# A graph layer on one core: drains of the dense pass exchanged for semaphores and a new order

### What is the reference?

```
x = x + gnn(layernorm(x), src, dst)          # x: 50000 x 256, 12500 edges used of the sorted list
x = x + ffn(layernorm(x)[None])[0]           # top half of the rows by a router weight

def gnn(h, row, col, Wq, bq, Wk, bk, Wv, bv, Wo, bo):
    q = (h @ Wq + bq) * scaling;  k = h @ Wk + bk;  v = h @ Wv + bv      # 8 heads of 32
    s = einsum('ehd,ehd->eh', q[row], k[col])
    p = exp(s - segment_max(s, row)[row])
    attn = p / segment_sum(p, row)[row]
    return segment_sum(attn[:, :, None] * v[col], row) @ Wo + bo
```

### Which lines change?

Drains on VectorE between a writer and its reader in the dense pass go. The writer signals a semaphore, the reader waits for it. The copy of the gate moves behind the second bn_stats, one group further ahead; bn_aggr of group j+2 moves ahead of the gain of group j-1; the product behind the scale (`d_shift`) and `d_dots` are put between the additions of `d_x`. `dve.sem_inc(aside, 1)` carries a wait where an instruction would have two.

```diff
             def d_stats(j, jj, q, n=G):
                 dve.wait_ge(d_in[q], jj * 16 + 16)
                 for k in range(n):
-                    dve.bn_stats(st_a[:, k, :], xg[:, q, k, 0:D])
+                    last_ = dve.bn_stats(st_a[:, k, :], xg[:, q, k, 0:D])
+                last_.then_inc(d_sa, 1)
+
+            def d_gate(j, q, n=G, ready=None):
+                if ready is not None:
+
+                    dve.wait_ge(d_sb, ready + 1)
+                dve.tensor_copy(gate[:, q, :, 0:n], gate_n[:, :, ds(j * G, n)])
 
             def d_flags(j, jj, q, u, n=G):
-                dve.tensor_copy(gate[:, q, :, 0:n], gate_n[:, :, ds(j * G, n)])
+
+                dve.wait_ge(d_sa, j + 1)
                 dve.wait_ge(d_hst[u], (j // 2 if isinstance(j, int) else jj * 2 + q // 2) * 16 + 16)
                 dve.tensor_copy(hx[:, u, 0:n, 259], cnt_n[:, ds(j * G, n)])
...
             def d_scale(j, q, u, n=G):
                 dve.wait_ge(d_sd, j + 1)
                 dve.reciprocal(rs[:, u, 0:n], hx[:, u, 0:n, 258])
-                dve.tensor_tensor(sdk[:, q, 0:n], hx[:, u, 0:n, 258], gate[:, q, 1, 0:n], ALU.mult)
-                dve.drain()
+                dve.tensor_tensor(sdk[:, q, 0:n], hx[:, u, 0:n, 258], gate[:, q, 1, 0:n], ALU.mult).then_inc(d_rec, 1)
+
+            def d_shift(j, u, n=G):
+                dve.wait_ge(d_rec, j + 1)
                 dve.scalar_tensor_tensor(nmr[:, u, 0:n], hx[:, u, 0:n, 256], -1.0, rs[:, u, 0:n],
                                          ALU.mult, ALU.mult).then_inc(d_rs, 1)
...
-            def d_second(jj, u, n=G):
+            def d_second(j, jj, u, n=G):
                 dve.wait_ge(d_ust[u], jj * 32 + 16)
+                dve.sem_inc(aside, 1)
                 for k in range(n):
-                    dve.bn_stats(st_b[:, k, :], x1[:, u, k, 0:D])
-                dve.drain()
+                    dve.wait_ge(d_x1, j * G + (k + 1))
+                    last_ = dve.bn_stats(st_b[:, k, :], x1[:, u, k, 0:D])
+                last_.then_inc(d_sb, 1)
+
+            def d_means1(j, u, n=G):
                 for k in range(n):
                     last_ = dve.bn_aggr(nt[:, u, k, 0:2], st_b[:, k, :])
                 last_.then_inc(d_var1, 1)
...
-                dve.tensor_tensor(dot[:, u, 0:n], x1[:, u, 0:n, D + 1], sdk[:, q, 0:n], ALU.mult)
-
-            def d_gain(u, n=G):
+                dve.tensor_tensor(dot[:, u, 0:n], x1[:, u, 0:n, D + 1], sdk[:, q, 0:n], ALU.mult).then_inc(d_inv, 1)
+
+            def d_gain(j, u, n=G):
+                dve.wait_ge(d_inv, j + 1)
                 dve.tensor_scalar(gain[:, u, 0:n], nt[:, u, 0:n, 2], 1.0, None, ALU.add)
                 dve.scalar_tensor_tensor(shift[:, u, 0:n], nt[:, u, 0:n, 0], -1.0, nt[:, u, 0:n, 2],
                                          ALU.mult, ALU.mult).then_inc(d_gs, 1)
-                dve.tensor_tensor(dot[:, u, 0:n], dot[:, u, 0:n], x1[:, u, 0:n, D], ALU.add)
-
-            def d_dots(u, n=G):
+                dve.tensor_tensor(dot[:, u, 0:n], dot[:, u, 0:n], x1[:, u, 0:n, D], ALU.add).then_inc(d_sum2, 1)
+
+            def d_dots(j, u, n=G):
+                dve.wait_ge(d_sum2, j + 1)
                 dve.tensor_tensor(nt[:, u, 0:n, 3], dot[:, u, 0:n], nt[:, u, 0:n, 2], ALU.mult).then_inc(d_dot, 1)
...
                     d_inverse(j - 1, (q + 3) % 4, 1 - u)
                 if ahead:
                     d_flags(j + 2, *nxt, u, ahead)
-                dve.drain()
+                    d_means(j + 2, u, ahead)
                 if not first:
-                    d_gain(1 - u)
-                if ahead:
-                    d_means(u, ahead)
-                dve.drain()
+                    d_gain(j - 1, 1 - u)
+                d_x(j, q, u, first=(isinstance(j, int) and j < 2), which=range(2))
                 if not first:
-                    d_dots(1 - u)
-                d_x(j, q, u, first=(isinstance(j, int) and j < 2), which=range(2))
+                    d_dots(j - 1, 1 - u)
                 if ahead:
                     d_scale(j + 2, (q + 2) % 4, u, ahead)
-                d_x(j, q, u, which=range(2, G))
-                dve.drain()
-                d_second(i * 2 + q // 2, u)
+                d_x(j, q, u, which=range(2, 3))
+                if ahead:
+                    d_shift(j + 2, u, ahead)
+                d_x(j, q, u, which=range(3, G))
+                d_second(j, i * 2 + q // 2, u)
+                if gates:
+                    d_gate(j + 3, (q + 3) % 4, gates, ready=j)
+                else:
+                    dve.wait_ge(d_sb, j + 1)
+                    dve.sem_inc(aside, 1)
+                d_means1(j, u)
```

More of the change, by code:

```diff
@@ L399, in gnn_ffn_kernel @@
         d_dot = sem("d_dot")
+        d_sa = sem("d_sa")
+        d_inv = sem("d_inv")
+        d_sum2 = sem("d_sum2")
+        d_rec = sem("d_rec")
+        d_sb = sem("d_sb")
         d_flags0 = sem("d_flags0")
@@ L1592, in d_stats, with d_means @@
                 for k in range(n):
-                    dve.bn_stats(st_a[:, k, :], xg[:, q, k, 0:D])
+                    last_ = dve.bn_stats(st_a[:, k, :], xg[:, q, k, 0:D])
[4 more added lines that the diff above has]
+                dve.tensor_copy(gate[:, q, :, 0:n], gate_n[:, :, ds(j * G, n)])
             def d_flags(j, jj, q, u, n=G):
-                dve.tensor_copy(gate[:, q, :, 0:n], gate_n[:, :, ds(j * G, n)])
+                dve.wait_ge(d_sa, j + 1)
                 dve.wait_ge(d_hst[u], (j // 2 if isinstance(j, int) else jj * 2 + q // 2) * 16 + 16)
                 dve.tensor_copy(hx[:, u, 0:n, 259], cnt_n[:, ds(j * G, n)])
-            def d_means(u, n=G):
+            def d_means(j, u, n=G):
                 for k in range(n):
@@ L1639, in d_gain, with d_slot @@
                                          ALU.mult, ALU.mult).then_inc(d_gs, 1)
-                dve.tensor_tensor(dot[:, u, 0:n], dot[:, u, 0:n], x1[:, u, 0:n, D], ALU.add)
-            def d_dots(u, n=G):
+                dve.tensor_tensor(dot[:, u, 0:n], dot[:, u, 0:n], x1[:, u, 0:n, D], ALU.add).then_inc(d_sum2, 1)
+            def d_dots(j, u, n=G):
+                dve.wait_ge(d_sum2, j + 1)
                 dve.tensor_tensor(nt[:, u, 0:n, 3], dot[:, u, 0:n], nt[:, u, 0:n, 2], ALU.mult).then_inc(d_dot, 1)
-            def d_slot(i, q, first=False, ahead=G):
+            def d_slot(i, q, first=False, ahead=G, gates=G):
                 j = i * 4 + q
@@ L1676, in _ @@
                 d_stats(u, 0, u)
+                d_gate(u, u)
                 d_flags(u, 0, u, u)
-                dve.drain()
-                d_means(u)
+                d_means(u, u)
                 d_scale(u, u, u)
+                d_shift(u, u)
+            d_gate(2, 2)
             for q in range(4):
@@ L1770, in _ @@
             d_loop(cuts[4], LOOPS)
[L1771 to L1777, removed]
+            d_slot(LOOPS, 0, ahead=1, gates=None)
+            d_slot(LOOPS, 1, ahead=None, gates=None)
+            d_inverse(NGRP - 1, 1, 1)
+            d_gain(NGRP - 1, 1)
+            d_dots(NGRP - 1, 1)
             d_x(NGRP, 2, 0, 1)
-            dve.drain()
-            d_second(NGRP // 2, 0, 1)
+            d_second(NGRP, NGRP // 2, 0, 1)
+            dve.wait_ge(d_sb, NGRP + 1)
+            dve.sem_inc(aside, 1)
+            d_means1(NGRP, 0, 1)
             d_inverse(NGRP, 2, 0, 1)
[L1782 to L1785, removed]
+            d_gain(NGRP, 0, 1)
+            d_dots(NGRP, 0, 1)
             def heads(t):
```

### What did one profiled run look like?

How to read it: one execution, slowest core, us unless ns; L and a number is a source line. 1 busy time by engine, 2 the same in 40 slices (tenths; PEclk the granted TensorE clock), 3 DMA queues, 4 the chain that set the end, 5 groups by cost and what they waited for, 6 DMA issues and landing times.

```text
span 3116.6 us, 55598 instructions
## 1 busy us (share of the span) xinstructions
PE 2462.9 (79%) x14688; PEld 1573.4 (50%) x14688; DVE 2200.7 (71%) x6734; ACT 1772.7 (57%) x3557; POOL 1692.1 (54%) x1929
## 2 busy tenths in 40 slices
PE   0475778686887389999999941089999999999998
PEld 0132556464665244444444420057676666767666
DVE  7898899899998368888888845645555555555554
ACT  0497668585886366777777730055545455454553
POOL 2577167474760347777777740155555555555553
PEclk9998899898998789999999965589999999999999
DMA  2101557475675211111111100011111111111111
GB/s 65 35 1 18 200 188 248 164 246 183 224 245 182 100 33 52 56 55 53 53 54 53 39 24 21 6 40 50 49 48 49 48 50 50 47 48 47 50 50 36
DMA packets 155522, 253.82 MB, mean 81 GB/s; under 512 B 59392, under 2 KB 112196, under 8 KB 155466
## 3 DMA queue, kind: packets, MB, share of 16 engines
q1 hardware_dynamic: 87208, 158.45, 14.6%
q0 software_dynamic: 63840, 91.29, 10.7%
q10 hardware_dynamic: 4418, 3.42, 0.4%
HBM read 113.60 MB, written 162.11 MB: 88 GB/s over the span
## 4 chain that ended last, share of the span: by engine, by line
PE 39%; POOL 18%; issue 17%; DVE 12%; ACT 8%; DMA 3%; DVEq 2%; POOLq 1%; SPq 0%; ACTq 0%
PE half L1261 25%; PE sort_ps L1261 8%; POOL space L641 7%; POOL out L671 3%; POOL norm_t L671 3%; PE sort_ps L1059 3%; ACT space L832 2%; ACT space L810 2%; POOL list L601 2%; PE tp_ps L1270 1%; ACT space L818 1%; DVE space L1593 1%; DMA space<-in_x 1%; DMA list<-pay_blk,idx_blk 1%; DVE space L1625 1%
## 5 line engine op out<-in xcount | busy, mean ns | idle before, releaser
L601 POOL DMA_INDIRECT list<-pay_blk,idx_blk x440 | 464.5, 1056 | 191.9 <-issue 98.6
L1261 PE MATMUL half<-w2s,space 128*128 128x256 f16 x4704 | 536.7, 273 | 0.0
L1088 PE MATMUL half<-wvoe,space 128*128 128x258 f32 x1564 | 430.9, 403 | 122.7 <-ACT space L818 75.2
L1261 PEld LDWEIGHTS half<-w2s,space 128*128 128x128 f16 x4704 | 460.3, 98 | 62.4
L1162 PE MATMUL half<-wqkv_s,space 128*128 128x512 f16 (+1 forms) x1956 | 424.4, 354 | 9.2 <-ACT space L887 7.8
L1088 PEld LDWEIGHTS half<-wvoe,space 128*128 128x128 f32 x1564 | 277.5, 198 | 202.0 <-DVE space L1618 138.3
L725 POOL DMA_INDIRECT out<-space x196 | 195.2, 996 | 226.1 <-DVE space L2223 181.3
L999 ACT ACTIVATE space<-half,b1s 128x512 f16<-128x512 f32 x196 | 134.7, 687 | 297.5 <-PE half L1261 289.3
L641 POOL DMA_INDIRECT space<-hx_t,space x224 | 239.9, 1071 | 84.1 <-issue 59.8
L1261 PE MATMUL half<-space,w1s 128*128 128x512 f16 x1176 | 274.0, 383 | 6.0 <-DVE space L2203 3.9
L717 POOL DMA_INDIRECT space<-out,space x196 | 200.1, 1021 | 133.6 <-issue 133.6
(11 more groups left out here) (508 smaller groups left out, 4970.8 us busy)
## 6 DMA issues: line engine op xcount, KB each, us to landing
hx_t<-space SPq DMA_DIRECT2D x78, 650.0 KB, 3.3
space<-in_x SPq DMA_DIRECT2D x78, 640.0 KB
out<-space SPq DMA_DIRECT2D x78, 640.0 KB
list<-pay_blk,idx_blk POOLq DMA_INDIRECT x440
out<-space POOLq DMA_INDIRECT x308, 2.4
space<-hx_t,space POOLq DMA_INDIRECT x224
space<-out,space POOLq DMA_INDIRECT x196, 2.8
space<-norm_t,space POOLq DMA_INDIRECT x196, 2.3
```

Of the source, the lines that this page charges most:

```text
L601: pool.indirect_dma_start(lists[k % 2], IDX(ap=idx_blk[0:n, u, c:c + 1], axis=0), pay_blk[0:n, u, c:c + 1], None, bounds_check=list_end, o ...
L1088: pe.matmul(ps, ht[:, u, k, c * P:(c + 1) * P], wvoe[:, c, :], start=(c == 0), stop=False)
L1261: last_ = pe.matmul(ps, lhs(a), rhs(b), start=(n == 0), stop=(n == len(steps) - 1))
```

### How long did it take before?

| What | Value |
| --- | --- |
| time of the profiled execution | 3118.34 us |
| its span in the trace | 3116.6 us |
| busy: PE, DVE, ACT, POOL | 2462.9, 2200.7, 1772.7, 1692.1 us |
| 500 to 700 us (dense pass): PE, DVE, ACT, POOL busy | 149.94, 182.68, 145.18, 118.52 of 200 us |
| rank passes 1, 2 and 3 begin (L1384) | 373.53, 562.74, 751.64 us |
| POOL issues the load of a list (L614), first and last | 333.9, 934.5 us |
| VectorE takes up the last list (L1692) | 942.47 us |
| issue of L614 to landing, min/median/max | 2.8/3.9/6.0 us |

### What did the forecast say?

VectorE and ScalarE together bound the dense pass, POOL's lists its three stretches; 3 to 5 us of slack plus 10 us from 19 other slots made about 14 us, 3103 us. No range was given; the slower case was 3129 us.

### Did it help?

The edit hardly moved the run time (-0.3%).

| What | Before | After |
| --- | --- | --- |
| time, median | 3117.2 us (3115.72 to 3121.83, 7 runs) | 3108.66 us (3102.88 to 3109.53, 7 runs) |
| ratio, 95% interval | | 0.997, 0.996 to 0.9979 |
| span of the profiled execution | 3116.6 us | 3106.9 us |
| rank passes 1, 2 and 3 begin | 373.53, 562.74, 751.64 us | 369.2, 559.52, 749.14 us |
| last list taken up | 942.47 us | 938.49 us |

The kernel is 8.5 us faster, 14 us were forecast. The first fence is one slot after the change, VectorE and ScalarE, as the earlier trace rows before (L1653 was L1633, L1612 was L1598, L1658 was L1637, L1616 was L1602, L811 was L805, L832 was L826).

The account below looks back on a forecast made before the run.

Parts of the forecast that it names:

- two circles of waits: Dense pass: VectorE's work and ScalarE's square-root round share the limit of an 8.15 us slot; both must shorten.
- ScalarE's idle time ahead of the square root: Dense pass slot: ScalarE's idle 1.36 us falls to roughly 0.75 us, as bn_aggr runs ahead of the gain.
- a drain costs 0.1 to 0.16 us at four of five places: Dense pass slot: removing drains takes 0.45 to 0.6 us off VectorE's work; estimated slot 7.6 us.
- The fifth drain: Dense pass slot: removing it saves nearly nothing, since the wait on d_sb still comes right behind the last bn_stats.
- the 8 slots before the first rank pass: Dense pass start: list is 36 us early, so each slot gives its full 0.55 us.
- the three stretches with a list: Three stretches of 20 slots, each ending at a list from POOL: they give only POOL's slack, 3 to 5 us together.
- the 11 slots behind: Dense pass after the last stretch: each slot gives its full 0.55 us.
- The way to slower: Dense pass slots: waits on VectorE's own semaphores cost more than drains, 0.15 us more per slot, 12 us, 3129 us.

### Why was the prediction right in kind and too large by 5.5 us?

The main cause of the measured outcome: the change makes a slot of the dense pass 0.42 to 0.47 us shorter, which over 79 slots is worth 33 us, but the three stretches of 20 slots that end with a list sorted by POOL don't get shorter, since POOL's scatter pass sets their length. VectorE waited 24.6 us for lists after the change, 0.2 us before. Shown by a run: with 4, 24, 24 and 24 slots instead of 8, 20, 20 and 20 ahead of the four lists, so that all waits for lists together are 0.3 us, the changed kernel took 3081.99 us; the kernel before with the same places took 3114.98 us, within the scatter of its time with its own (ratio 0.9994, 0.9984 to 1.0003). So 8.5 us of 33 us were collected.

The steps of the prediction, one by one:

- **That two circles of waits, VectorE's own work in a slot and the round through ScalarE's square roots, must both shorten, and both do.** Right. ScalarE's idle time ahead of the square root went from 1.36 us to 0.85 us, 0.1 us less of a cut than forecast. With 24 slots ahead of each list, putting only the gain back ahead of bn_aggr cost 12.6 us, 11.1 us of it as VectorE's longer waiting for ScalarE; putting back only the five drains cost 46 us. These two add up to more than the 33 us of the whole change. With the drains back, VectorE's own work is the longer circle, and it waits only 0.7 us in all for ScalarE, so the gain of the order is lost with them; and the semaphore waits stay beside the drains, where the two add up.
- **That a drain costs 0.1 to 0.16 us at four of five places, and the slot falls from 8.15 to 7.6 us.** Nearly: 7.66 to 7.73 us. Five drains put back cost 0.58 us per slot and used up 0.2 us of VectorE's waiting, for ScalarE and for loads of x, so about 0.16 us each by estimate, with the semaphore waits still there. The fifth drain, behind the second bn_stats, was counted at nothing, and the wait that stands in its place costs more than it did: 0.16 to 0.17 us pass between the last bn_stats and the gate's copy, where 0.08 us passed behind the drain. Small VectorE operations with nothing between them start 0.07 to 0.10 us apart while each lasts about 0.16 us, before the change and after it. The Trainium skill, in "VectorE: DVE Perf Modes", section "The DRAIN you can't avoid", says that the next operation does not start until the pipeline is empty, with or without a semaphore. It adds that a next operation that is not held starts earlier. The traces here show that second case wherever nothing is waited for: the starts overlap.
- **That the 8 slots before the first rank pass give 4.4 us.** Right: rank pass 1 begins at 369.2 instead of 373.53 us, 4.3 us earlier.
- **That the three stretches with a list give their slack, 3 to 5 us together.** This is the step that failed. From the start of rank pass 1 to the last list's use it took 568.94 us before and 569.29 us after: nothing. The slack was there, and more than forecast: before the change the list for rank pass 2 landed 1.3 us and the last one 4.8 us before VectorE took it up, 6.1 us together. But POOL's chain, which the forecast took to stay as long as it was, came out longer: from the start of a rank pass to the issue of the list's load 183.3, 182.85 and 182.85 us before, 185.24, 184.69 and 184.67 us after, 5.6 us together. Of each 1.8 to 1.9 us, 1.0 to 1.5 us stand in POOL's wait for its last scatters ahead of the load (2.98 to 3.01 us before, 4.02 to 4.55 us after), and 0.6 us in rank pass 2 itself. The three loads then took 14.7 us to land, 13.8 us before. 5.6 + 0.9 us used up the slack.
- **That the 11 slots behind give 6 us.** 4.7 us: from the last list's use to the first gather it took 130.66 us before and 125.96 us after. The last of these slots is the short tail of one tile; whether it saves less was not measured.
- **The way to slower, that waits for VectorE's own semaphores cost more than drains.** They don't as a whole. The wait right behind its writer does, by 0.08 us, and the waits beside drains do: the kernel with both and the new order took 3128.03 us, 13 us more than the one with drains alone and the old order.

Why POOL's last scatters took longer to land stays open, and the denser dense pass does not explain it. The hardware queue with the dense pass's loads and stores held 67.4% of the 16 engines' time between 590 and 740 us before and 73.8% after. But in the changed kernel with 24 slots per stretch it held 74.9%, and the last scatters ahead of the third list's load took 1.95 us; with the five drains put back it held 64.1%, and they took 4.56 us. In the six traces, one of each kernel, the chain from a rank pass to the load of its list took 182.6 to 185.2 us, without an order by that share. How much of the 5.6 us belongs to the change and how much to the one run that was traced is not known.

### What carries over to other kernels?

When an engine's program is cut by points where it takes up another engine's result, measure the slack at each point before multiplying a saving by the number of rounds; then move the points, which here cost nothing and turned 8.5 us into 35 us (3116.66 to 3081.99 us). The other engine's chain to such a point does not hold its length to the microsecond either: here it spread over 2.6 us, more than the slack at two of the three points, so 1 or 2 us of slack are not to be counted on. Semaphores instead of drains pay where other work stands between writer and reader; right behind the writer they cost more than the drain, and with both in place one pays for both.

### What did the runs show of the hardware?

- A VectorE instruction that waits for a semaphore signalled by the VectorE instruction right in front of it starts 0.16 to 0.17 us after that one's end (the gate's copy behind the second bn_stats, 67 times, 10.9 us in all). Behind a drain the next instruction, bn_aggr, started 0.08 us after the same bn_stats.
- Drain and such a wait at one place add up to 0.20 to 0.29 us.
- Five waits for semaphores that other work had signalled before, ahead of five bn_stats, cost nothing that shows: the group lasted 1.73 us before and 1.72 us after.
